# A decoder on one core: the softmax scale of causal attention moved into Q, and the spectral convolution worked in halves by parity

### What does this kernel compute?

```python
q, k, v = split(lora_linear(x, w_attn, b_attn, la_attn, lb_attn))
k, v = fake_quant(k, kv_scale, kv_zero_point), fake_quant(v, kv_scale, kv_zero_point)
p = softmax(causal(q @ k.T * 16 ** -0.5))
y = p @ v
```

```python
Kf = rfft(K, n=2 * L)
xf = rfft(x, n=2 * L, axis=1)
y = irfft(xf * Kf.T[None], n=2 * L, axis=1)[:, :L]
return y + x * D_skip
```

### What was edited?

The scale goes into Q: ScalarE's activation at L387 multiplies Q by `kscale` and adds the bias times `kscale` (`bq`, one small new instruction of VectorE). The exponential of the attention then has no scale operand.

In the convolution the casts and subtractions at the start go in four pieces each way, by tensor and parity, and TensorE waits for the piece that each tile reads; ScalarE evicts all six tiles of a block before it casts the block before; `H` and `L` are made in halves, even and odd, and the second loop waits for the half that it reads.

```diff
+            bq = st.sb("bq", [P, DC])
...
                         act.wait_ge(mm, m + 1)
-                        act.activation(dst, pm[:, m % 6, :], ACT.Identity, bias=bqk[:, w, c:c + 1]).then_inc(ev, 1)
+                        if w:
+                            act.activation(dst, pm[:, m % 6, :], ACT.Identity, bias=bqk[:, 1, c:c + 1]).then_inc(ev, 1)
+                            continue
+                        act.wait_ge(scaled, 1)
+                        act.activation(dst, pm[:, m % 6, :], ACT.Identity, bias=bq[:, c:c + 1], scale=kscale[:, 0:1]).then_inc(ev, 1)
...
                 dve.wait_ge(inv, 2)
+                dve.tensor_scalar(bq[:], bqk[:, 0, :], kscale[:, 0:1], None, ALU.mult).then_inc(scaled, 1)
...
-                        act.activation(Pr[:, s % 2, u, j, c0:N], ST[:, u, c0:N], ACT.Exp,
-                                       scale=kscale[:, 0:1]).then_inc(exp_done, 1)
+                        act.activation(Pr[:, s % 2, u, j, c0:N], ST[:, u, c0:N], ACT.Exp).then_inc(exp_done, 1)
...
+        splits = [(h, l, x, odd) for h, l, x in ((uh, ul, U), (kh, kl, KN)) for odd in range(2)]
+        halves = [(by_odd(h, odd), by_odd(x, odd)) for h, l, x, odd in splits]
...
-                pe.wait_ge(lo, 2)
...
                             pe.wait_ge(ev, q * NBK + n + 1)
+                            pe.wait_ge(lo, n // 2 + 1 if n < 4 else n - 1)
...
-                                pe.wait_ge(ld, f + 1)
+                                pe.wait_ge(ld, 2 * f + odd + 1)
...
-                act.copy(uh[:], U[:]).then_inc(hi, 1)
-                act.copy(kh[:], KN[:]).then_inc(hi, 1)
+                for h, x in halves:
+                    act.copy(h, x).then_inc(hi, 1)
...
                 def high(q):
-                    act.wait_ge(abd, 2 * (q + 1))
-                    act.copy(H[:, q, :, :], ab[:]).then_inc(hd, 1)
+                    for odd in range(2):
+                        act.wait_ge(abd, 2 * q + odd + 1)
+                        act.copy(H[:, q, 2 * odd:2 * odd + 2, :], ab[:, 2 * odd:2 * odd + 2, :]).then_inc(hd, 1)
...
-                        if q and n == 3:
-                            high(q - 1)
+                    if q:
+                        high(q - 1)
...
                 def low(q):
-                    dve.wait_ge(hd, q + 1)
-                    dve.tensor_tensor(L[:, q, :, :], ab[:], H[:, q, :, :], ALU.subtract).then_inc(ld, 1)
+                    for odd in range(2):
+                        j = slice(2 * odd, 2 * odd + 2)
+                        dve.wait_ge(hd, 2 * q + odd + 1)
+                        dve.tensor_tensor(L[:, q, j, :], ab[:, j, :], H[:, q, j, :], ALU.subtract).then_inc(ld, 1)
```

More of the change, by code:

```diff
@@ L332, in quantized_projections @@
         inv, stored, ones_done = st.sem("inv"), st.sem("stored"), st.sem("ones_done")
-        kint, qhi, qmid = st.sem("kint"), st.sem("qhi"), st.sem("qmid")
+        kint, qhi, qmid, scaled = st.sem("kint"), st.sem("qhi"), st.sem("qmid"), st.sem("scaled")
+        bq = st.sb("bq", [P, DC])
         qlo, qr1 = [st.sem(f"qlo{c}") for c in range(DC)], [st.sem(f"qr1{c}") for c in range(DC)]
@@ L620, in _, with causal_attention @@
                 low(len(pairs) - 1)
-def causal_attention(nc, K, name, QP, KP, Qs, Ks, slots, ld, V, Y, kscale):
+def causal_attention(nc, K, name, QP, KP, Qs, Ks, slots, ld, V, Y):
     HP = NH // 2
@@ L2691, in convolution, with by_odd @@
         NBK = 6
+        def by_odd(x, odd):
+            return x[:].rearrange("p (b o t) d -> p b o t d", b=x.shape[1] // LB, o=2)[:, :, odd, :, :]
+        splits = [(h, l, x, odd) for h, l, x in ((uh, ul, U), (kh, kl, KN)) for odd in range(2)]
+        halves = [(by_odd(h, odd), by_odd(x, odd)) for h, l, x, odd in splits]
         def spectrum(x):
@@ L2775, in low @@
                 def low(q):
-                    dve.wait_ge(hd, q + 1)
-                    dve.tensor_tensor(L[:, q, :, :], ab[:], H[:, q, :, :], ALU.subtract).then_inc(ld, 1)
+                    for odd in range(2):
+                        j = slice(2 * odd, 2 * odd + 2)
+                        dve.wait_ge(hd, 2 * q + odd + 1)
+                        dve.tensor_tensor(L[:, q, j, :], ab[:, j, :], H[:, q, j, :], ALU.subtract).then_inc(ld, 1)
                 dve.sem_inc(ba, 2)
-                for n, (l, h, x) in enumerate(((ul, uh, U), (kl, kh, KN))):
+                for n, (h, l, x, odd) in enumerate(splits):
                     dve.wait_ge(hi, n + 1)
-                    dve.tensor_tensor(l[:], x[:], h[:], ALU.subtract).then_inc(lo, 1)
+                    dve.tensor_tensor(by_odd(l, odd), by_odd(x, odd), by_odd(h, odd), ALU.subtract).then_inc(lo, 1)
                 for q in range(FB):
@@ L2801, in _ @@
                         low(q - 1)
-                        dve.wait_ge(ld, q)
+                        dve.wait_ge(ld, 2 * q)
                     dve.wait_ge(joined, 2 * q + 2)
@@ L3472, in decoder @@
                                   (Qs, Ks, slots, ld))
-            causal_attention(nc, K, "a0", QP, KP, Qs, Ks, slots, ld, V, K.XN, kscale)
+            causal_attention(nc, K, "a0", QP, KP, Qs, Ks, slots, ld, V, K.XN)
         with ExitStack() as cross:
```

### What does the profiler show before the change?

The page is one execution under the profiler, slowest core; times in us unless marked ns, Lnnn a source line. Parts: engine busy times, 40 slices in busy tenths (PEclk is TensorE's granted clock), DMA queues, the critical chain, the costliest instruction groups (busy, mean ns, idle before and its releaser), DMA issues. The chain is left out here.

```text
span 2637.0 us, 39124 instructions
## 1 busy us (share of the span) xinstructions
PE 2015.1 (76%) x14401; PEld 1034.8 (39%) x14401; DVE 1599.9 (61%) x3002; ACT 1080.3 (41%) x1890; POOL 769.7 (29%) x987
## 2 busy tenths in 40 slices
PE   6698887888479989699999953777386693388991
PEld 3333334323332226133333322444152362277981
DVE  3767673486347875678888545997474306365442
ACT  3367775143103435477777722222220312144330
POOL 3122220253113440746655201332000000422225
PEclk9789997898689999799999976687698796599996
DMA  5100001000100002100000033000110200343113
GB/s 183 60 22 22 24 16 30 0 1 2 35 0 1 1 13 84 64 31 32 29 33 28 11 124 111 2 2 2 38 64 32 70 0 5 125 171 109 50 45 104
DMA packets 79900, 117.12 MB, mean 44 GB/s; under 512 B 17815, under 2 KB 57763, under 8 KB 78181
## 3 DMA queue, kind: packets, MB, share of 16 engines
q1 hardware_dynamic: 71125, 102.72, 11.4%
q0 software_dynamic: 3664, 9.32, 1.2%
q10 hardware_dynamic: 4928, 2.62, 0.4%
HBM read 80.23 MB, written 34.14 MB: 43 GB/s over the span
## 5 line engine op out<-in xcount | busy, mean ns | idle before, releaser
L1181 DVE TENSOR_REDUCE a_mx<-a_SM 128x2 f32<-128x1024 f32 x256 | 299.7, 1216 | 65.6 <-PE a_SM L1054 65.3
L1164 ACT ACTIVATE a_P<-a_ST 128x512 f32<-128x512 f32 x512 | 292.6, 598 | 105.6 <-PE a_ST L1080 104.5
L876 ACT ACTIVATE a_P<-a_ST,a_scale 128x512 f32<-128x512 f32 (+3 forms) x384 | 206.3, 588 | 84.0 <-PE a_ST L788 82.5
L891 DVE TENSOR_REDUCE a_mx<-a_SM 128x2 f32<-128x1024 f32 (+1 forms) x192 | 176.2, 951 | 66.8 <-PE a_SM L753 37.8
L1080 PE MATMUL a_ST<-a_Q,a_K 98*128 98x512 bf16 (+1 forms) x512 | 187.1, 392 | 22.2 <-DMA a_Q<-a_MS 12.7
L1099 PE MATMUL a_OP<-a_P,a_V 128*32 128x256 f32 (+1 forms) x1792 | 157.9, 424 | 4.1 <-ACT a_P L1164 0.7
L723 POOL TENSOR_SCALAR_AFFINE_SELECT a_P<-a_P 128x128 f32<-128x128 f32 (+1 forms) x256 | 77.1, 306 | 242.7 <-ACT a_P L876 241.5
L788 PE MATMUL a_ST<-a_Q,a_K 50*128 50x512 bf16 (+3 forms) x384 | 119.3, 358 | 24.1 <-ACT a_P L876 23.6
L3178 POOL CAST work<-work 128x512 bf16<-128x512 f32 x92 | 73.9, 841 | 209.2 <-PE experts_py L3267 194.9
L3347 DVE TENSOR_TENSOR experts_hl<-work 128x512 bf16<-128x512 f32 x92 | 83.8, 969 | 80.3 <-POOL work L3178 80.3
L3251 PE MATMUL experts_ph<-experts_x,experts_w1h 128*128 128x256 bf16 x736 | 126.8, 276 | 3.4 <-DVE experts_x L3341 1.7
(11 more groups left out here) (578 smaller groups left out, 4497.6 us busy)
## 6 DMA issues: line engine op xcount, KB each, us to landing
work<-L_ffn_W SPq DMA_DIRECT2D x16, 1024.0 KB, 6.0
conv_tab<-dft_tables SPq DMA_DIRECT2D x8, 1024.0 KB, 4.9
bias_hankel<-bias_rows SPq DMA_DIRECT2D x16, 448.0 KB, 6.0
a_K<-a_k_parts SPq DMA_DIRECT2D x96, 64.0 KB
a_Q<-a_q_parts SPq DMA_DIRECT2D x96, 64.0 KB
expert_rows<-zeros SPq DMA_DIRECT2D x1, 5888.0 KB, 23.0
experts_x<-expert_rows SPq DMA_DIRECT2D x23, 256.0 KB, 3.0
expert_results<-params SPq DMA_DIRECT2D x23, 256.0 KB, 2.2
```

The source lines that it names most:

```text
L876: act.activation(Pr[:, s % 2, u, j, c0:N], ST[:, u, c0:N], ACT.Exp, scale=kscale[:, 0:1]).then_inc(exp_done, 1)
L891: dve.tensor_reduce(mx[:, g % 2, qt, k0 // N, :], SM[:, c % 2, :, 0:kn], AX.X, ALU.max).then_inc(mx_read, 1)
L1164: act.activation(Pr[:, s % 2, u, j, :], ST[:, (4 * s + x) % 2, :], ACT.Exp, scale=scale).then_inc(exp_done, 1)
L1181: dve.tensor_reduce(mx[:, g % 2, qt, k0 // N, :], SM[:, c % 2, :, :], AX.X, ALU.max).then_inc(mx_read, 1)
```

### How fast was the old version?

| | us |
|---|---|
| median of three runs | 2634.31 (2629.5 to 2645.07) |
| the profiled execution | 2638.67 |
| its span | 2637.0 |
| TensorE busy in the span | 2015.1 (76%) |
| VectorE busy | 1599.9 (61%) |
| ScalarE busy | 1080.3 (41%) |
| GpSimd busy | 769.7 (29%) |

### What was predicted before the run?

TensorE and ScalarE were taken to wait on each other in attention; the convolution had idle gaps. Terms -12 + 0.2 - 3.5 - 5.25 - 3.0 = -23.5 us gave 2615.1 or 2610.8, put at 2612 us; range 2600 to 2627.

### Did it help?

Change in run time: -1.1%.

| | before | after |
|---|---|---|
| median, us | 2636.19 (4 runs, 2629.50 to 2645.07) | 2607.10 (4 runs, 2604.15 to 2609.02) |
| ratio | | 0.9887, 95% interval 0.9855 to 0.9918 |
| profiled execution, us | 2638.67 | 2606.99 |
| its span, us | 2637.0 | 2605.4 |

The forecast was 2612 us, in a range of 2600 to 2627. In the profiled executions the span is 31.6 us shorter. Attention's sixteen groups give 21.1 us of it (312.3 to 291.2), the convolution from first cast to last matmul 10.8 us (139.66 to 128.90).

What follows compares the result with a forecast made beforehand.

Steps and rivals of the forecast that it cites:

- The exponential without its operand: Attention: each exponential 0.09 us shorter, ten of 24 on a group's chain, 0.9 us a group; -12 us in all.
- The reading that runs of activations hide the operand: Attention: overlap hides the operand in runs, so only five of ten exponentials gain; about -6 us; no chance given.
- The scale in Q: Eviction of Q: eight activations get a second pointer operand, 0.11 us each, mostly hidden; +0.2 us.
- Start: Convolution's start: with casts and subtractions in pieces, TensorE starts when the first table lands; -3.5 us.
- Eviction ahead of the cast: Convolution: block 3's copies no longer stand behind a cast, TensorE paces the blocks, block 3 begins earlier; -5.25 us.
- Halves: Convolution's second loop: block 3's low part is made in halves and its even half reaches TensorE earlier; -3.0 us.
- The sum of the convolution: Convolution: start 3.5, eviction order 5.25 and halves 3.0 us add up to -11.75 us.
- the term that I took as the same: Convolution's end: the 174 matmuls behind the second gap stay at 39.12 us.
- The clock: Rival: a half-clock attention group more gives 2619 us, none 2605; chance 0.07 up or down.
- the two chains: Attention's chain through the exponentials, forecast at -12 us, and the convolution's, forecast at -11.75 us.
- TensorE's share of work: Attention: TensorE's busy share in a group rises to 16.5 of 17.8 us; used against a falling clock.
- Slower than before: Rival: shorter exponentials change TensorE's rhythm and half clock takes four more attention groups, 2641 us; chance 0.03.

Runs made afterwards that it cites:

- the operand alone: Changed kernel with a column of zeros as bias of the exponential: 2626.06 us, ratio 0.9944 to the kernel before; exponential 686 ns.
- the order edit: Kernel before with only all six tiles of a block evicted ahead of the previous block's cast: 2630.99 us in one run, kernel before beside it 2641.28.
- the first table alone: Changed kernel with the convolution's second table and D_skip row issued only after the first table landed: 2605.12 us, ratio 0.9862 to the kernel before.
- two kernels with all but equal work: Changed kernel with a zero bias column in the exponential, 2626.06 us; kernel before with only the convolution's edits, 2630.92 us.

### Why was the prediction right, step by step?

- **The exponential without its operand** (-12 us). The duration (598 forecast, 596 measured), the saving per group (0.9, measured 0.90 in the window) and the mechanism hold; the operand alone brings it back. Over fifteen groups at or near full clock it makes about 13.7 us (15 x 0.91), so the tenth taken off was not needed. The last group, at half clock, gained nothing: 23.7 us before, 24.1 after. I wrote that each of TensorE's waits would end earlier; one wait is as long as before, and there are fewer. Attention's 21.1 us hold 7.3 us more: the group of 26.0 us in the earlier trace rows has no counterpart.
- **The reading that runs of activations hide the operand** falls. The page "ScalarE: Activation LUTs" of the Trainium skill, section "What ACT_TABLE_LOAD costs", gives about 93 ns for each pointer operand; here the steps are 87 to 90 ns (596 or 598 to 685 or 686) and 85 to 86 ns (to 771) on 128x512 tiles, so the page's size agrees roughly. With groups 0.91 and 1.02 us longer, and starts in a run 0.58 us apart against 0.49, the operand counts in runs as well.
- **The scale in Q** (+0.2). The activation takes 0.09 us more, and nothing of it shows: attention starts at 109.2 us, at 109.5 before.
- **Start** (-3.5): TensorE started 3.45 us earlier, released by the table, as forecast; alone the part gave 3.1 at TensorE's start and 3.2 at the second gap.
- **Eviction ahead of the cast** (-5.25): 5.32 alone. **Halves** (-3.0): 2.98 by the part that the order edit leaves. A block of TensorE is 15.60 us and not the 15.4 of my division, which averaged over a stretch that leaves out the first long matmuls; TensorE paces either way.
- **The sum of the convolution** (-11.75): at the end of the second gap 11.55, at the last matmul 10.76. The 0.8 us are in the term that I took as the same: the 174 matmuls behind it took 39.91 us, not 39.12, as more of them ran at half clock (granted 3 to 5 us after their start: 0.64, and 1.00 before). With the first table alone they took 37.7 behind the same gaps, so this term moves by 2 us from one execution to another.
- **The clock.** I gave the spell of half clock no cause, and a chance of 0.07 either way. This is the step that was weakest, and in the profiled execution it is this rival that came: one group less at half clock, for which I gave 2605 us. Without it the sum from the profiled 2638.67 was 2615.1; measured were 2606.99, and 7.3 of the 8.1 us between them are that group. The range would have held the median without it too, near 2614. That the median lies 5 us under the forecast is not the work of the two chains, whose errors (1.7 us too little, 1.0 too much) nearly cancel. The spell is gone in all six profiles with the short exponential, was there in five of six with one operand column, and the clock was lowest in the one with two. The median fell 29.1 us where the two chains explain 13.7 + 10.8 = 24.5; the 4 to 5 us left fit such a spell missing in a part of the runs, but two kernels with all but equal work differ by 4.9 us in their medians, so they do not show it. What makes the spell come stays open.
- **TensorE's share of work.** I wrote that it would rise to 16.5 of 17.8 us. By busy time it did not (15.68 of 17.80 us after, 16.52 of 18.70 before: 0.88 both times), with as many matmuls in a group. The ends of matmuls are modelled in a profile, so a part of either number need not be work. The busy share does not say why the clock holds, and my argument against the rival *Slower than before* rested on a rise that did not come.

### What carries over to other kernels?

Where two engines hand tiles to each other through two buffers, take operand columns out of the instruction on the way: follow one period's chain, count the instructions on it, and multiply by the saving of one. Find out what a cast waits for before putting copies behind it in the same list. And lay unavoidable idle time where slow matmuls behind it are still covered: here closing one gap left a longer one in front of work that nothing covers. Before a time is explained by an edit, look whether the granted clock moved in stages that the edit does not touch.

### What was not expected of the hardware?

A stage whose matmuls wait 0.65 us again and again lost TensorE's full clock for 14 to 24 us at a time between equal groups, in five profiles of six with one operand column in the exponential. Granted clock over 140 to 370 us was 1.00 in six profiles without an operand column in the exponential, 0.95 to 1.00 in six with one, and 0.83 in one with two. There 85 ns more on an engine that is not full came with 56 us more in the one run. With twelve more matmuls in each group of that last kernel it was 0.99 in the one profile, the fastest of four runs. The cause of the spell is not shown.
